# Two chained conv_seq layers: the x load of later tiles as two DMAs, 120 rows and 8 rows

### Which function is being tuned?

```python
wI = w + eye(16)
ret = einsum('BGMTS,GMN->BGNTS', x, wI)
ret += einsum('BGITS,BTGIM->BGMTS', einsum('BGMTS,BTGIM->BGITS', x, qw1), qw2)
ret += einsum('BGITS,BSGIM->BGMTS', einsum('BGMTS,BSGIM->BGITS', x, kw1), kw2)
ret += x * qdd[row, channel] + x * kdd[column, channel]
```

### What does the change do?

The loads of the first tile stay as they are. From the second tile on, each chunk of x is loaded by two DMAs, rows (partitions) 0 to 119 and rows 120 to 127, both of which raise the chunk's semaphore by 16, and the waits for it count accordingly.

```diff
+MOST_ROWS = 120
+        def x_parts(tile):
+            return (slice(0, MOST_ROWS), slice(MOST_ROWS, P)) if tile else (slice(0, P),)
+
+        def x_there(tile, c):
+            return x_loaded[tile % 2][c], sum(16 * len(x_parts(t)) for t in range(tile % 2, tile + 1, 2))
...
             def load_x(tile, c, behind=None):
                 if behind is not None:
-                    sp.wait_ge(x_loaded[tile % 2][behind], tile // 2 * 16 + 16)
+                    sp.wait_ge(*x_there(tile, behind))
...
-                sp.dma_start(outer[:, first:first + CHUNK_PAIRS, :, :].rearrange("p a t w -> p a (t w)"),
-                             strips(x, tile, c)).then_inc(x_loaded[tile % 2][c], 16)
+                there = outer[:, first:first + CHUNK_PAIRS, :, :].rearrange("p a t w -> p a (t w)")
+                for rows in x_parts(tile):
+                    sp.dma_start(there[rows], strips(x, tile, c)[rows]).then_inc(x_loaded[tile % 2][c], 16)
...
-                        pe.wait_ge(x_loaded[tile % 2][block_of(*group) // CHUNK_GROUPS], tile // 2 * 16 + 16)
+                        pe.wait_ge(*x_there(tile, block_of(*group) // CHUNK_GROUPS))
```

### What does the profiler show before the change?

One profiled execution on the slowest core, in us unless ns is written; L12 is line 12 of the kernel. 1 busy time (PEld: TensorE's weight loads), 2 busy tenths in 40 slices (PEclk: granted clock), 3 DMA queues, 4 the chain that ended last, 5 costly groups with the idle time before them and its releaser, 6 DMA issues.

```text
span 396.5 us, 18709 instructions; the slowest of 8 cores (390.2 to 396.5 us)
## 1 busy us (share of the span) xinstructions
PE 331.7 (84%) x8504; PEld 314.6 (79%) x8504; DVE 259.9 (66%) x349; ACT 226.0 (57%) x466; POOL 126.0 (32%) x144
## 2 busy tenths in 40 slices
PE   8879998898777878689866888788977679999994
PEld 8879898788776867689765787788876678999994
DVE  4496388865644777675664687786546488974763
ACT  1354568866634667677564667657545455655340
POOL 0376588870000256666300006830000033430000
PEclk9999999999988999999999999999989999999998
DMA  6999966774899776555899885534799871003998
GB/s 137 302 279 301 284 176 160 169 179 105 213 293 305 198 174 166 167 170 167 216 318 309 254 214 171 180 119 124 187 284 293 233 180 45 3 5 89 253 265 246
DMA packets 77806, 78.65 MB, mean 198 GB/s; under 512 B 8096, under 2 KB 73632, under 8 KB 77728
## 3 DMA queue, kind: packets, MB, share of 16 engines
q1 hardware_dynamic: 77728, 77.46, 69.3%
HBM read 43.89 MB, written 33.55 MB: 195 GB/s over the span
## 4 chain that ended last, share of the span: by engine, by line
PE 61%; issue 13%; ACT 10%; SPq 8%; DVE 3%; DMA 3%; POOL 0%
PE prod L631 57%; ACT ring_swap L535 8%; SPq L353 4%; SPq L386 3%; PE prod L582 3%; DMA outer<-x_tiles 3%; ACT inner L548 2%; PE own_table L582 2%; DVE ring_own L488 1%; DVE outer L519 1%; POOL ring_swap L473 0%; DVE inner L519 0%; ACT outer L548 0%; SPq L403 0%; SPq L362 0%
## 5 line engine op out<-in xcount | busy, mean ns | idle before, releaser
L631 PE MATMUL prod<-inner,ring_swap 64*64 64x128 f32 x4096 | 273.9, 279 | 29.6 <-issue 15.0
L631 PE MATMUL prod<-outer,ring_own 64*64 64x128 f32 x4096 | 273.7, 280 | 25.8 <-issue 15.8
L631 PEld LDWEIGHTS prod<-outer,ring_own 64*64 64x64 f32 x4096 | 255.4, 185 | 36.8 <-issue 28.5
L631 PEld LDWEIGHTS prod<-inner,ring_swap 64*64 64x64 f32 x4096 | 256.6, 185 | 34.2 <-ACT ring_swap L535 16.5
L519 DVE TENSOR_TENSOR outer<-prod,outer 128x512 f32<-128x512 f32 x128 | 88.2, 690 | 81.3 <-PE prod L631 81.3
L548 ACT ACTIVATE inner<-prod 128x512 f32<-128x512 f32 x128 | 75.0, 605 | 91.5 <-PE prod L631 91.4
L519 DVE TENSOR_TENSOR inner<-prod,inner 128x512 f32<-128x512 f32 x128 | 85.6, 687 | 30.4 <-PE prod L631 29.4
L548 ACT ACTIVATE outer<-prod 128x512 f32<-128x512 f32 x128 | 74.9, 597 | 51.8 <-PE prod L631 51.5
L325 POOL TENSOR_TENSOR pool_factors<-pool_factors 128x512 f32<-128x512 f32 x31 | 33.3, 1075 | 92.8 <-DMA pool_factors<-q_factors 88.6
L535 ACT ACTIVATE ring_swap<-prod,same_e 128x256 f32<-128x256 f32 x128 | 50.0, 479 | 16.0 <-PE prod L582 16.0
L488 DVE TENSOR_TENSOR ring_own<-own_table,same_e 128x1024 f32<-128x1024 f32 x32 | 38.9, 1217 | 10.1 <-PE prod L631 7.7
(11 more groups left out here) (25 smaller groups left out, 34.6 us busy)
## 6 DMA issues: line engine op xcount, KB each, us to landing
outer<-x_tiles SPq DMA_DIRECT2D x64, 512.0 KB, 7.1
out_tiles<-outer SPq DMA_DIRECT2D x128, 256.0 KB, 4.2
pool_factors<-q_factors SPq DMA_DIRECT2D x28, 280.0 KB, 5.6
outer<-q_factors SPq DMA_DIRECT2D x4, 280.0 KB, 10.7
pool_factors<-k_factors SPq DMA_DIRECT2D x6, 140.0 KB, 4.9
outer<-k_factors SPq DMA_DIRECT2D x2, 140.0 KB, 4.3
base_sb<-base SPq DMA_DIRECT2D x2, 8.0 KB, 2.6
```

The source lines that it names most:

```text
L631: last = pe.matmul(prod[there * HALF:(there + 1) * HALF, bank(*group), j, :], ring[stream][rows, at % RINGS, :, :, one - first_matrix(tile ...
```

### How long did it take before?

| | us |
|---|---|
| Median of 3 runs | 400.19 |
| Lowest and highest | 397.96, 404.14 |
| Profiled execution: time | 398.27 |
| Profiled execution: span of its slowest core | 396.5 |
| Spans of the 8 cores | 390.2 to 396.5 |
| TensorE matmuls busy | 331.7 (84% of the span) |
| VectorE busy | 259.9 (66%) |
| ScalarE busy | 226.0 (57%) |
| GpSimd busy | 126.0 (32%) |

### Faster or slower?

New time over old: 1.0121, so slower.

The changed kernel takes 403.22 us (median of 4 runs, 402.03 to 407.21), the kernel before 399.07 us in the same sessions. The ratio is 1.0121 with a 95% interval of 1.0067 to 1.0175: 4 to 5 us slower, where 389 us were predicted. Executions that were disturbed on one die (its cores over 1% longer at a lower granted clock), or that took over 1.5% longer than the fastest of their kernel, are left out of the ratios and of the mean spans.

A forecast was written before the change was run, and what follows sets the result against it. The prediction took TensorE to bound the middle of the kernel, with part of its loss being late program pages. It summed 400.2 - 14 + 3 = 389 us, with 378 to 401 us as the range.

The forecast's parts named there:

- 2 us of the gain are taken back: Where the ScalarE spreads set the pace, another 2 us of the expected gain was to be lost again.
- The stops are late program pages: Middle of the kernel: TensorE's stops (2.44 and 0.93 us) are program pages, late because a DMA engine is busy.
- x makes the pages late: Between 77 and 335 us, while x of later tiles arrives, lies most issue idle: 30.8 us matmuls, 43.0 weight loads.
- TensorE is at 9 tenths in slices 34 and 35: Support for late pages: where the page shows next to no DMA traffic, TensorE is at 9 tenths.
- Without x on the last engine its stops go: Last engine loses x, about half its data; if pages come through it, 13 to 15 us less of stops.
- 120 rows run on 15 engines: Changed x loads, 48 of 64: 120 rows were assumed to divide over 15 engines, 8 rows each.
- 1 us for x, as TensorE waits only 3.6 us for it: Charge for 9 rows instead of 8 on other engines (0.9 us a load) and 48 more issues: 1 us.
- Slower, if the page engine gets nine rows, 404 us: Pages on another engine, 9 rows for 8: stops grow, x 1 us later; over 2% slower had chance 0.10.
- an eighth of 30.8 us: Growth of stops in the slower case; 30.8 us is the idle time named issue before matmuls.

The follow-up runs named there:

- run 4: Not a follow-up run: the words come from "TensorE had run 4 matmuls in the 3.5 us", where run is a verb.

### Why was the prediction wrong?

The prediction was 389 us against 400, between 378 and 401. TensorE stops again and again without waiting for anything that the profile shows; it took these stops for program pages (blocks of TensorE's instructions) that arrive late because a DMA engine is busy with data. If they come through the last of the 16 engines, it said, the change, which takes x off that engine, removes 14 us of stops; the price is 1 us for x, and 2 us of the gain are taken back. The kernel took 403.2 us against 399.1, 1.2% more (0.7 to 1.8%).

**Main cause of the measured outcome.** The second DMA of each load became a link in SyncE's chain of loads. SyncE holds each of the nine early loads of a tile until the one ahead has landed, and both parts now have to land. When the chain waited for the 120 row part alone, everything else of the change left as it was, the kernel took 399.3 us, ratio 1.0024 (0.9990 to 1.0058) against 1.0121 (1.0067 to 1.0175). The granted clock is no rival to this: 0.984 with the change and 0.983 with the shorter wait, in the mean of cores and runs. A step of the chain grew from 4.75 to 5.2 us in tile 1. Parts of 112 and 16 rows, even over all engines, still cost 0.9% (0.5 to 1.2%), so uneven rows are not the whole of it.

**"The stops are late program pages": held as far as it was tested.** They come every 125 matmuls, about 250 instructions, and the instruction queue moves 16.4 KB a packet, 254 TensorE instructions. The trace's records of that queue show more. On core 0 before the change its packets ended at 145.38, 148.98, 154.83, 159.71, 164.18 and 168.80 us. TensorE's chain on that core (start us, us, what) has a pause behind each, which ends 1.2 to 1.5 us later:

```profile
145.27 1.36 issue
...
150.41 0.02 issue
...
154.81 1.50 issue
...
160.14 1.05 issue
...
165.02 0.56 issue
...
169.40 0.58 issue
```

On all eight cores between 60 and 340 us 192 of 229 stops of over 0.25 us before matmuls ended 0.9 to 1.7 us behind the end of such a packet, 1.4 us in the median. There were 424 packets, so by chance about a sixth of the stops would have done so. With 8 of 128 rows of x in tiles 2 and 3 it was 134 of 177 stops, and again 1.4 us: with less x fewer pages come late, and the time from a page to the restart stays. The Trainium skill, "Runtime: NRT & Kernel Launch", section on instruction fetch mechanics, says that a sequencer fetches its program in blocks of 16 KiB, 256 instructions, and that crossing a block is mostly hidden. The size agrees with this trace; that it is mostly hidden does not hold here, with 27.1 us of stops before matmuls between 60 and 340 us.

**"x makes the pages late": half right.** With 8 of 128 rows of x loaded in tiles 2 and 3 those stops fell from 27.1 to 16.6 us and the kernel took 381.3 us, in a single run. In the row stage of tile 1 (row matrices, where x of tile 2 is loaded) stops of 0.3 to 1.4 us stayed on the slowest core nearly without x, so they are not all x's doing. One support of this step was weak: that TensorE is at 9 tenths in slices 34 and 35 (counted from 0), where hardly any DMA runs. Before the change it is at 9 tenths in slices 37 and 38 too, where DMA is at 9 tenths again with stores. No stop falls between 355 and 385 us on any core, but the matmuls are slower there as well, 300 in 15 to 18 us against 11 to 13 in the row stages, so these slices tell neither way.

**"Without x on the last engine its stops go": the step that failed.** The prediction put 14 us on it, on the condition that pages come through that engine, and had no row that names an engine. With 120 rows alone in tiles 2 and 3, no engine loaded more than before and one with no x of these tiles, the kernel took 399.05 us, ratio 1.0011 (0.9970 to 1.0052), and the stops were 26.1 us against 27.1. Nothing came back. Of the 2 us that were to be taken back from the gain no run shows anything, as there was no gain. On which engine the pages travel, and whether it is an engine's queue that delays them or the traffic as a whole, no run tells.

**"120 rows run on 15 engines": right.** The small packets fell by one a chunk where 120 rows are loaded alone (8096 to 8064 for 32 chunks) and rose by seven where 8 rows follow (8096 to 8432 for 48). The Trainium skill, "DMA: Bandwidth & Descriptors", section "Why a DMA increments its semaphore by 16 and not by 1", has it that the number of engines is the largest up to 16 that divides the outer dimension of both access patterns, and that they are the lowest-numbered ones for a DMA issued by SyncE. The first half agrees with these counts; which numbers the engines have, no run here shows.

**"1 us for x, as TensorE waits only 3.6 us for it": mis-sized, and looked for in the wrong queue.** TensorE's waits for x rose by 2 us on the profiled cores and by 0.5 us in the mean of all, and say little. The row to read was SyncE's, 79.8 us in 24 waits for x: with the change the pair of issues is 0.87 us where one was 0.38, each wait is 0.3 us longer, and this comes back at every link of the chain. The kernel lost 4.5 us in the mean span of its cores (393.1 to 397.6).

**"Slower, if the page engine gets nine rows, 404 us": near the time, not by its reason.** Its own terms, an eighth of 30.8 us and 1 us on 400.2, add up to 405. The stops before matmuls did grow by 2.5 us (27.1 to 29.6), though not on cores 0 to 3 (28.0 to 27.9). But they were 30.4 us where the chain waited for the first part alone, with the nine rows still there, and the kernel then took 399.3 us. With 112 and 16 rows, where no engine has a ninth, they were 31.6 us on cores 0 to 3.

**How the slower chain reaches TensorE stays open.** It looked like the column factors that SyncE issues inside the chain: GpSimd's table of them, `k_pieces`, came 3.4 us late, and TensorE waited for it. Issued one step ahead they came 4.2 us earlier, that wait was gone, and the kernel took 404.0 us all the same, with the stops between 60 and 88 us at 6.8 us where they had been 5.3. Stops also grow in the row stage of tile 2, 238 to 280 us, from 3.4 to 5.4 us. They follow the second DMA (4.9 us with it in tiles 2 and 3 only, 3.4 with 120 rows alone), but they were 5.9 us where the chain waited for the first part alone, which had its time back.

A stop there costs more than its length. With the change the granted clock fell to the lower of its two levels, 1.2 for 2.4 GHz, for 3.4 or 6.8 us on seven cores in this stretch, on two cores before (0.954 and 0.990 in the mean, by estimate 1.5 us of 42). On core 1 TensorE had run 4 matmuls in the 3.5 us before it fell, and 116 in the 6.8 us of the lower level. The columns are the stretch, its length, busy us and count of matmuls, weight loads, VectorE, ScalarE and GpSimd, then clock, DMA share and GB/s:

```profile
257.00:260.50 3.50, 0.49 (x4) 0.30 (x4) 0.50 (x1) 0.60 (x1) 3.34 (x4) 1.00 0.37 94
260.50:267.30 6.80, 6.07 (x116) 6.10 (x120) 3.04 (x4) 1.78 (x3) 2.48 (x2) 0.50 0.58 155
267.30:275.00 7.70, 7.70 (x241) 7.65 (x238) 6.27 (x9) 4.18 (x9) 1.90 (x1) 1.00 0.33 82
```

But the clock was 0.949 in the same stretch where the chain waited for the first part alone. Nor does the length of a step settle it: it is 4.95, 4.98 and 4.51 us in the three tiles there, and 4.97, 4.99 and 4.45 us with 112 and 16 rows, which cost 0.9% where the other cost 0.2%. So in single executions neither the stops nor the clock nor the step account for the gain. The edit shows that the chain's wait for the second part is the cause, not by which wait of TensorE it acts.

### What carries over to other kernels?

Before a resource is freed for a suspected victim, find a row or a cheap run that puts the victim on it; here one run with the 120 rows alone would have shown that to free the last engine gives nothing back. A DMA split in two pays a second issue and a second landing at each link of a chain in which loads wait for the load ahead. Let the chain wait for the large part, and only the reader for both: here that was 0.2% where it had been 1.2%. And when a late input looks like the cause, bring it early once: a wait that vanishes without the time moving had another limit beside it.

### What did the runs show of the hardware?

Late program pages can hold TensorE: some 125 matmuls of 64x64 matrices with their weight loads take 3.8 us, then a stop of up to 2.8 us follows in stages with x traffic, and of 0.2 to 1.8 us (all eight cores) in the row stage of tile 1 with hardly any. The 16 KB packets of the instruction queues take about 1.1 us (median 1.0 to 1.1 before and after, up to 2.6), and this hardly changes with the load of x (mean 1.13 us before, 1.10 with 8 rows). From a packet's end to the restart it is 1.4 us in the median, with x and nearly without.

A stop can take the granted clock with it. Before the change it fell to its lower level 17 times between 60 and 340 us on the eight cores, each time for 3.4 us, and each time a stop of 1.3 to 2.8 us ended within 1.5 us of the fall.

The number of engines of a DMA can be read from the packets under 512 B: over 48 chunks, +336 with 120 and 8 rows and +768 with 112 and 16 rows (16 a chunk).
